# A selective-scan block with experts on one core: the residue of B and C moved to GpSimd, and the order of four smaller things changed

## What was changed

GpSimd takes the residue of B and C, in float32 from bcrow, of which ScalarE now copies 64 rows in place of 32; VectorE took it from the bank. dt_product no longer waits for the residue. Two of the eight h1 copies are made inside ScalarE's stretches with other tables, ahead of its next table load (at n == 2, and within exps at n == 7). VectorE's shared_gate and its additions to x come behind the scans of their step. Before the loop GpSimd works out dt and dtu half by half, and SyncE stores and spreads them in that order; in the loop the first half of dtu waits for the first half of dt alone.

```diff
--- before.py
+++ after.py
@@ -129,7 +129,7 @@
         seq = [sb(f"seq{k}", [P, HIST + T]) for k in range(2)]
         S = [sb(f"S{k}", [3 * BC, T], bf16) for k in range(2)]
         Rm = sb("Rm", [2 * BC, T])
-        bcrow = sb("bcrow", [BC, T])
+        bcrow = sb("bcrow", [2 * BC, T])
         dtr = sb("dtr", [RANK, T])
         sp4 = sb("sp4", [P, 4 * HALF * T])
         absx, relx, expx, onex = (sp4[:, k * HALF * T:(k + 1) * HALF * T].rearrange("p (h t) -> p h t", h=HALF)
@@ -332,6 +332,7 @@
         PIECE_AT = ((-4, -2, 0, 2, 4, 6, 8, 10), (-2, 0, 2, 4, 6, 8, 10, 12), (-2, -1, 2, 3, 6, 7, 9, 10))
         FETCH_AT = ((0, 0, 1, 2, 3, 4, 6, 7), (0, 1, 2, 3, 4, 5, 7, 8), (0, 0, 2, 3, 4, 5, 6, 7))
         H1_OUT = (3, 5, 7, 9, 11, 13, 15, 17)
+        H1_INSIDE = (0, 3)
         GATED_AT = (0, 2, 4, 6, 8, 10, 12, 14)
         Y_OUT = (1, 5, 9, 12)
 
@@ -456,7 +457,6 @@
             for h in range(HALF):
                 store_dt(0, 0, h)
                 spread_dt(0, 0, h)
-            for h in range(HALF):
                 store_dtu(0, 0, h)
                 spread_dtu(0, 0, h)
 
@@ -609,8 +609,8 @@
                 if n in (7, 8):
                     h = n - 7
                     if h == 0:
-                        pool.wait_ge(f_dt, HALF * (g + 1))
                         pool.wait_ge(f_u, 2 * g + 2)
+                    pool.wait_ge(f_dt, HALF * g + h + 1)
                     pool.tensor_tensor(dtu[:, h, :], dt[:, h, :], u[k][:, h, :], ALU.mult).then_inc(f_dtu, 1)
 
             def newton(g, stat, st_sem, y2_sem, nw_sem):
@@ -647,6 +647,12 @@
                     done = pool.tensor_tensor(sview[:, a], cview[:, a], rview, ALU.mult)
                 done.then_inc(f_seq, 1)
 
+            def residue(g, k):
+                pool.wait_ge(f_hi, g + 1)
+                pool.wait_ge(f_cr, g + 1)
+                after(pool, f_mid, g)
+                pool.tensor_tensor(Rm[:, :], bcrow[:, :], S[k][0:2 * BC, :], ALU.subtract).then_inc(f_res, 1)
+
             def low_part(g, k):
                 pool.wait_ge(f_mid, g + 1)
                 pool.tensor_tensor(S[k][0:BC, :], Rm[0:BC, :], S[k][0:BC, :], ALU.subtract).then_inc(f_lo, 1)
@@ -686,10 +692,11 @@
             history(1, 1, False)
             newton(1, st, f_st, f_y2, f_nw)
             sequence(1, 1)
+            residue(0, 0)
             low_part(0, 0)
+            for n in (3, 4, 7, 5, 6, 8):
+                softplus_tail(n, 0, 0)
             front_centre(2, 0, 2)
-            for n in range(NS):
-                softplus_tail(n, 0, 0)
 
             def batch(b, first, last):
                 for j in range(JC):
@@ -710,6 +717,8 @@
                         pool.tensor_tensor(hC[m], hs[:, (NS * j + n) % HRING, :, :],
                                            Cs[k][:, n % NPH // 2, :].unsqueeze(1).to_broadcast([P, HALF, T]),
                                            ALU.mult).then_inc(m_hC, 1)
+                        if front and n == 0:
+                            residue(g + 1, 1 - k)
                         if front1 and n == 1:
                             newton(g + 2, st, f_st, f_y2, f_nw)
                         if front1 and n == 2:
@@ -822,7 +831,8 @@
                 nsc.activation(dtr[:, :], M0[RK:RK + RANK, 0:T], ACT.Copy).then_inc(f_rank, 1)
                 nsc.activation(S[k][:, :], M0[0:3 * BC, 0:T], ACT.Copy).then_inc(f_hi, 1)
                 after(sc, f_cst, 16 * g)
-                nsc.activation(bcrow[:, :], M0[0:BC, 0:T], ACT.Copy).then_inc(f_cr, 1)
+                after(sc, f_res, g)
+                nsc.activation(bcrow[:, :], M0[0:2 * BC, 0:T], ACT.Copy).then_inc(f_cr, 1)
 
             def bc_mid(g, k):
                 sc.wait_ge(f_res, g + 1)
@@ -836,7 +846,7 @@
                 nsc.activation(relx[:, h, :], (M0, M1)[h][:, 0:T], ACT.Relu, bias=db[:, h:h + 1])\
                    .then_inc(f_abs, 1)
 
-            def exps(g, with_exp=None, with_ln=None):
+            def exps(g, with_exp=None, with_ln=None, shared_group=None):
                 sc.wait_ge(f_abs, 2 * g + 2)
                 after(sc, m_dts, 16 * HALF * g)
                 after(sc, m_dtus, 16 * HALF * g)
@@ -851,6 +861,8 @@
                     with_ln()
                 sc.wait_ge(f_one, g + 1)
                 nsc.activation(onex[:, :, :], onex[:, :, :], ACT.Copy, bias=-1.0).then_inc(f_e1, 1)
+                if shared_group is not None:
+                    h1_copy(shared_group, H1_INSIDE[1], E1)
                 exp_and_ln()
 
             def square(g, cen_done, sq_done, src, dst, var_done):
@@ -1003,7 +1015,7 @@
                         if not first:
                             G, phase = group_of(b, j), j % GC
                             for q in range(PH):
-                                if phase == H1_OUT[q] // NS and n == H1_OUT[q] % NS:
+                                if q not in H1_INSIDE and phase == H1_OUT[q] // NS and n == H1_OUT[q] % NS:
                                     h1_copy(G, q, E1)
                         if n == 2:
                             if front:
@@ -1011,6 +1023,8 @@
                             silu_z(g, k)
                             if not first and j % GC == 1:
                                 shared_silu(group_of(b, j))
+                            if not first and j % GC == 0:
+                                h1_copy(group_of(b, j), H1_INSIDE[0], E1)
                             exp_and_ln()
                         if front and n == 4:
                             bc_hi(g + 1, 1 - k)
@@ -1026,7 +1040,7 @@
                             rows_copy(g - 3, 1 - k, M1)
                         if front and n == 7:
                             abs_relu(g + 1, 0)
-                            exps(g + 1)
+                            exps(g + 1, shared_group=group_of(b, j) if not first and j % GC == 0 else None)
                         if front and n == 8:
                             bc_mid(g + 1, 1 - k)
                         if front and n == 12:
@@ -1148,15 +1162,6 @@
                 nv.tensor_tensor(dst, xchunk(b, j), ps.unsqueeze(1).to_broadcast([P, RR, CP]),
                                  ALU.subtract).then_inc(done, 1)
 
-            def residue(g, k):
-
-                v.wait_ge(f_hi, g + 1)
-                v.wait_ge(f_cr, g + 1)
-                v.wait_ge(f_rank, g + 1)
-                after(v, f_mid, g)
-                after(v, f_lo, g)
-                nv.tensor_tensor(Rm[:, :], M0[0:2 * BC, 0:T], S[k][0:2 * BC, :], ALU.subtract).then_inc(f_res, 1)
-
             def shared_gate(G, q, ps):
                 v.wait_ge(e_sil, G + 1)
                 v.wait_ge(e_ps, 3 * PH * G + PH + q + 1)
@@ -1195,7 +1200,6 @@
                 last = nv.tensor_copy(w2p[:, r * IK * P:(r + 1) * IK * P].rearrange("p (k m) -> p k m", k=IK),
                                       hs_all[:, 0:IK * C].rearrange("p (k m r) -> p r k m", k=IK, r=RR)[:, r, :, :])
             last.then_inc(s_w2p, 1)
-            residue(0, 0)
             v.wait_ge(s_setup, SETUP + 5)
             nv.tensor_tensor(tkR, TB[0:2 * BC, 4:5], tkS[0:2 * BC, :], ALU.subtract).then_inc(s_setup, 1)
             v.wait_ge(s_setup, SETUP + 7)
@@ -1251,15 +1255,6 @@
                         after(v, m_h, i)
                         nv.tensor_tensor(dBu[1], dtuR[:, h * NQ + c + 1, :], Bq[:, 0:T], ALU.mult).then_inc(m_dBu, 1)
 
-                        if front and n == 1:
-                            residue(g + 1, 1 - k)
-                        if not first and j % GC == 1 and n in GATED_AT:
-                            shared_gate(group_of(b, j), GATED_AT.index(n), E1)
-                        if not first and j % GC == 2 and n in Y_OUT:
-                            r = Y_OUT.index(n)
-                            v.wait_ge(e_ps, 3 * PH * group_of(b, j) + 2 * PH + 2 * r + 2)
-                            xv = xgroup(b - 1, j // GC, r)
-                            nv.tensor_tensor(xv, xv, E1, ALU.add).then_inc(e_y, 1)
                         v.wait_ge(m_dA, i + 1)
                         after(v, m_hC, i - HRING + 1)
                         after(v, m_carry, NPAIR * g + (n - HRING) // 2 + 1)
@@ -1269,6 +1264,13 @@
                             scan = nv.tensor_tensor_scan(hs[:, m, e, :], dA[(NS * j + n) % AHEAD][:, e, :],
                                                          dBu[e], init, ALU.mult, ALU.add)
                             scan.then_inc((m_h0, m_h)[e], 1)
+                        if not first and j % GC == 1 and n in GATED_AT:
+                            shared_gate(group_of(b, j), GATED_AT.index(n), E1)
+                        if not first and j % GC == 2 and n in Y_OUT:
+                            r = Y_OUT.index(n)
+                            v.wait_ge(e_ps, 3 * PH * group_of(b, j) + 2 * PH + 2 * r + 2)
+                            xv = xgroup(b - 1, j // GC, r)
+                            nv.tensor_tensor(xv, xv, E1, ALU.add).then_inc(e_y, 1)
             batches(v, batch)
             back_variance(NCH - 2, M1[:, 0:CP])
```

(1 more changed line is left out.)

## The program it belongs to

```python
# x: (4, 512, 24, 24) float32
x = x + conv(_ln_c(x))                  # pixel shuffle by 2, then the scan below on 2,304 + 1 tokens
t = _to_tokens(x)
t = t + ffn(_ln_t(t))                   # 8 experts, 2 a token, and one shared expert
# conv, for one sequence: 256 inner channels, 16 states
x_dbl = einsum('bld,ed->ble', u, x_proj_w)
dt, Bm, Cm = split(x_dbl, [8, 24], axis=-1)
dt = softplus(einsum('blr,dr->bld', dt, dt_proj_w) + dt_proj_b)
def step(h, inputs):
    dt_t, B_t, C_t, u_t = inputs
    h = exp(dt_t[:, :, None] * A) * h + (dt_t * u_t)[:, :, None] * B_t[:, None, :]
    return h, einsum('bdn,bn->bd', h, C_t)
# shared expert: (silu(x @ sw1) * (x @ sw3)) @ sw2
```

## Baseline

| what | value |
|---|---|
| time, median of 3 | 2,363.06 us |
| the profiled execution: time, span | 2,365.38 us, 2,363.6 us |
| busy over the whole span: TensorE, VectorE, ScalarE, GpSimd | 90%, 55%, 44%, 52% |
| busy from 203 to 252 us (49 us, first image): TensorE, VectorE, ScalarE, GpSimd | 35.60, 48.24, 39.51, 47.83 us |
| busy from 638 to 686 us (48 us, first chunk of an image) | 37.96, 39.70, 34.95, 38.13 us |
| busy from 880 to 928 us (48 us) | 45.48, 47.16, 37.81, 46.57 us |
| VectorE's waits for TensorE's pieces ahead of shared_gate, 100 to 1,200 us | 6.5 us in 7 |
| granted clock of TensorE in these three stretches | 0.86, 0.86, 0.96 |

### One profiled run, no edit

One profiled execution on the slowest core, in us unless ns is written; L12 is line 12 of the kernel. 1 busy time (PEld: TensorE's weight loads), 2 busy tenths in 40 slices (PEclk: granted clock), 3 DMA queues, 4 the chain that ended last, 5 costly groups with the idle time before them and its releaser, 6 DMA issues.

```text
span 2363.6 us, 30197 instructions
## 1 busy us (share of the span) xinstructions
PE 2116.5 (90%) x8172; PEld 1141.4 (48%) x8173; DVE 1298.8 (55%) x2036; ACT 1038.7 (44%) x2114; POOL 1219.8 (52%) x1132
## 2 busy tenths in 40 slices
PE   5667778989889899898878999999999999999995
PEld 4223335555555555555446844444444444444443
DVE  2799999999989999999983411111111111111112
ACT  3787788877778777887732111101101101101100
POOL 3699998999889999899870001111111111111110
PEclk8678789999989999999989999999999999999996
DMA  5555655556545565555635231413132313141116
GB/s 191 145 143 142 160 141 139 145 136 155 149 129 137 143 155 144 142 144 140 159 93 197 90 120 19 132 27 125 26 93 61 130 27 126 24 133 22 23 22 169
DMA packets 156887, 271.71 MB, mean 115 GB/s; under 512 B 16800, under 2 KB 103944, under 8 KB 154192
## 3 DMA queue, kind: packets, MB, share of 16 engines
q1 hardware_dynamic: 147120, 247.61, 36.5%
q0 software_dynamic: 9632, 22.55, 5.2%
HBM read 222.58 MB, written 51.71 MB: 116 GB/s over the span
## 4 chain that ended last, share of the span: by engine, by line
PE 56%; issue 11%; ACT 10%; DVE 8%; POOL 8%; DMA 6%; SPq 1%; POOLq 0%; ACTq 0%; DVEq 0%
PE pair L1836 21%; PE single L1848 13%; PE pair L1557 7%; DVE WALL L1269 6%; POOL WALL L710 4%; DMA u<-xrows,gix 3%; PE pair L1563 3%; ACT WALL L993 2%; PE single L1475 2%; PE pair L1676 2%; ACT L796 1%; DMA WALL<-yrows 1%; POOL sp L608 1%; PE single L1512 1%; PE pair L1819 1%
## 5 line engine op out<-in xcount | busy, mean ns | idle before, releaser
L710 POOL TENSOR_TENSOR WALL<-WALL 128x768 f32<-128x768 f32 x384 | 694.6, 1814 | 50.9 <-DVE WALL L1269 39.3
L1269 DVE TENSOR_TENSOR_SCAN WALL<-WALL,carry,pair 128x384 f32<-128x384 f32 x640 | 610.2, 992 | 0.0
L1836 PE MATMUL pair<-WALL,zz 128*128 x1376 | 597.8, 592 | 2.0 <-ACT zz L1093 1.1
L993 ACT ACTIVATE WALL<-WALL,AnR 128x384 f32<-128x384 f32 x768 | 425.3, 605 | 48.1 <-DVE WALL L1269 32.6
L771 POOL DMA_INDIRECT yrows<-sp,aix x43 | 68.9, 1601 | 688.7 <-ACT sp L1105 671.0
L1836 PEld LDWEIGHTS pair<-WALL,zz 128*128 128x128 f32 x1376 | 258.1, 190 | 311.0 <-issue 311.0
L1423 DVE SCALAR_TENSOR_TENSOR sp<-XA,tab,pair 128x512 f32<-128x512 f32 x86 | 64.3, 747 | 567.0 <-ACT XA L1099 567.0
L1557 PE MATMUL pair<-XA,WALL 128*128 128x288 f32 x1024 | 298.1, 442 | 48.3 <-ACT XA L908 39.9
L1848 PE MATMUL single<-WALL,sp 128*128 x688 | 303.1, 593 | 2.7 <-issue 1.5
L1099 ACT ACTIVATE XA<-pair 128x512 f32<-128x512 f32 x86 | 51.4, 597 | 577.6 <-PE pair L1836 577.6
L1557 PEld LDWEIGHTS pair<-XA,WALL 128*128 128x128 f32 x1024 | 205.0, 205 | 127.3 <-issue 43.6
(11 more groups left out here) (262 smaller groups left out, 2261.2 us busy)
## 6 DMA issues: line engine op xcount, KB each, us to landing
WALL<-dtd SPq DMA_DIRECT2D x384, 192.0 KB, 3.9
WALL<-in_L_ffn_w_dram SPq DMA_DIRECT2D x24, 2048.0 KB, 13.8
WALL<-wsd SPq DMA_DIRECT2D x144, 256.0 KB, 3.2
WALL<-crows SPq DMA_DIRECT2D x96, 192.0 KB, 4.1
dtd<-sp SPq DMA_DIRECT2D x96, 192.0 KB, 2.8
WALL<-wsd SPq DMA_DIRECT2D x16, 768.0 KB, 4.6
X<-in_x_dram SPq DMA_DIRECT2D x4, 1152.0 KB, 6.5
xrows<-rows SPq DMA_DIRECT2D x24, 192.0 KB, 2.8
```

Source lines behind the costliest of these rows:

```text
L710: pool.tensor_tensor(hC[m], hs[:, (NS * j + n) % HRING, :, :], Cs[k][:, n % NPH // 2, :].unsqueeze(1).to_broadcast([P, HALF, T]), ALU.mult ...
L993: a = nsc.activation(dA[(NS * j + n) % AHEAD][:, e, :], dtR[:, h * NQ + c + e, :], ACT.Exp, scale=AnR[:, c + e, h, q:q + 1])
L1269: scan = nv.tensor_tensor_scan(hs[:, m, e, :], dA[(NS * j + n) % AHEAD][:, e, :], dBu[e], init, ALU.mult, ALU.add)
L1836: last = mm(bank[2 * w + q][:, :], xT[k][:, r, :], WALL[:, ds(off + (w * RR * I + r * I + q * 512), 512)], start=(r == 0), stop=(r == RR - 1))
```

## A guess before measuring

It took VectorE's scans to set the loop's pace, with GpSimd next and TensorE nearly full. Terms 5 + 9 + 4 + 6 = 24 us less gave 2,339 us, set at 2,341 for GpSimd possibly taking back more; range 2,322 to 2,359.

## Measured

Run time went down by 0.93%.

| kernel | median | runs | ratio to before, 95% interval |
|---|---|---|---|
| before | 2,363.03 us | 2,360.93 to 2,366.53 | |
| changed | 2,339.89 us | 2,339.76 to 2,346.51 | 0.9907 [0.9886, 0.9928] |

A forecast was written before the change was run, and what follows sets the result against it.

The forecast's parts named there:

- The residue: Scan loop, 24 chunks: VectorE loses 0.55 us each and 12.8 us of bcrow waits, GpSimd gains about 0.90 us each; net 5 us.
- The first image, which it was said may lose a little: First image's chunks, where nothing else stalls VectorE: the residue's move to GpSimd may lose a little there; no size given.
- The h1 copies: Scan loop, two copies ahead of a table load: about half of VectorE's 21.4 us wait for B's spread returns, 9 us.
- The gating and the y additions: Scan loop, behind the scans: waits for TensorE's pieces (6.5 and 10.0 us) mostly end, capped by GpSimd's load; 4 us.
- The start: Ahead of the loop: dtu's first half stored second, not third, so one store-and-wait (57.51 to 64.00 us) goes; 6 us.
- GpSimd as the next limit: Scan loop: GpSimd, busy 46.6 of 48 us, comes next after VectorE, so what VectorE loses is not gained in full.
- The strongest way to the other side: Whole kernel: GpSimd becomes the limit, later gating costs TensorE waits, only the start's 6 us gained; 2,374 us; slower 0.08.

## Review

### Why the prediction was right

The main cause of the 23 us is in three side changes and not in the one that gives the change its name. Taken back one at a time from the changed kernel, by differences of ratios: the gating and y additions behind the scans are worth 12 us, the earlier work on dt and dtu ahead of the loop 7 us (9.8 by the trace, 10 by the medians), the two h1 copies ahead of a table load 4 us (8.6 at the start of the last chunk), and the residue's move to GpSimd about -5 us, not told apart from nothing. By the ratios, each uncertain by some 6 us, these make 18 us; by the starts of the last chunk (15.5, 9.8, 8.6 and -0.2 us) they make 34, against 25.5 measured. How far the parts overlap is therefore not settled. Their order is: the four kernels with one part taken back, timed together, took 2,355.9, 2,350.0, 2,346.7 and 2,337.8 us. What each of the three would have given alone, added to the kernel before, no run shows. The total of 24 us that was forecast was right, but its four terms were not all of the right size. Their errors cancel, so that it came within 1 us is in part luck.

**The residue (5 us gained, it was said).** This step failed. The sum let VectorE's saving outweigh GpSimd's load. With this part alone the kernel before went to 2,363.41 us, ratio 0.9995 [0.9985, 1.0005]; with this part alone put back, the changed kernel went from 2,339.89 to 2,337.84 us. What the move takes out of VectorE (0.55 us a chunk, and the waits for ScalarE's copy bcrow) reappears, because these waits were never the residue's own: ScalarE reaches its copies late, and VectorE then waits at the gating, at y, or at the spread of B. With the residue on VectorE it waited 29.1 us there and 7.4 us at the gating and y; with it on GpSimd, 40.6 us at the gating and y. The 0.90 us that the subtraction costs on GpSimd were rightly priced: 0.90 us were measured. The first image, which it was said may lose a little, took 1.4 us longer, but that is not shown to be the residue's doing: with the move alone it took 270.9 us against 271.4 before. The last chunk of that image took 48.57 us in the changed kernel and 46.98 in the one with the gating put back, which had the residue on GpSimd too. In the first, eight matmuls of TensorE took 5.00 us at a granted clock of 0.55, and in the second 2.85 us at 1.00.

**The h1 copies (9 us).** Right in its mechanism, and in its size at the start of the last chunk (8.6 us); the times show 4 to 7 us. TensorE's 4.39 us wait for the fourth piece's copy became 0.52 us, and VectorE's wait for the spread of B that came to 21.4 us in all is gone from the list. But the forecast missed the two large numbers behind its small one: 23 us are won in the chunks that make h1 (48.6 to 44.7 us each), and 14 us are lost again in the gating chunks behind them (48.6 to 51.0 us).

**The gating and the y additions (4 us).** The term was too small by a factor of three: 12 us. It was read from VectorE's waits of before, 6.5 us at the gating and 10.0 us at y. With the gating alone put back ahead of the scans, the waits at the gating are 34.7 us; behind the scans they are 22.1 us, since the scans use the time in which TensorE finishes the piece. So the rest of the change had made this step dearer. A part of that comes from the residue: its move alone took the waits at the gating from 6.5 to 16.6 us. Whether the remainder is due to the shorter h1 chunks is not shown. A wait list of the kernel before doesn't price a step that another part of the same change makes critical.

**The start (6 us).** The mechanism was right and the term was a little small: the loop's first multiplication came 9.8 us earlier. The forecast counted only the store-and-wait of 6.5 us that leaves SyncE's queue. GpSimd also begins its softplus 3.8 us earlier (46.69 in place of 50.50 us), as it no longer subtracts the mean of the third chunk first. With the old order ahead of the loop put back alone, the first multiplication comes at 72.17 us in place of 63.56. The remaining 1.2 us or so come with the residue: moved alone, it gives 72.42 us in place of 73.38.

**GpSimd as the next limit.** Right in the first image and in part behind it, and a likely reason that the gains don't add up in the loop. GpSimd was busy for 47.56 of 48.57 us in the first image's last chunk. One more subtraction of 0.90 us in every chunk made the 23 chunks ahead of the last 11.6 us longer, out of some 20. So GpSimd sets the length of some chunks and has a share in that of others, by a path over ScalarE: its centring comes late, ScalarE's square waits for it (54.4 us before, 100.5 us after, and still 84.2 us with the residue back on VectorE), ScalarE is late with the copy dtr, TensorE's dt_product and the piece behind it are late, and VectorE waits 2.92 us for that piece. The strongest way to the other side that was named had GpSimd's 0.9 us paid in half of the chunks (11 us), 6 us of new waits of TensorE for the later gating, and nothing from the h1 copies. Its first part is of the size that the added subtraction cost. The others did not come: TensorE waited for the gating for 1.4 us in all (1.5 before), and the copies gave their gain. What remains open is how much of the gating chunks' 51.0 us is owed to GpSimd and how much to ScalarE's own order (two table loads and the silu of all of h1 in one row there); no run moved these alone.

### What to carry to other kernels

When several engines are within a few per cent of full, moving an instruction off the fullest to the next one can be worth nothing by itself, as here (ratio 0.9995 [0.9985, 1.0005]); look for the in-order queue in which something short stands behind something long. A wait that an instruction shows need not go when the instruction is moved, if its releaser is late: here it came up again at the next thing that hangs on that releaser. And price each part of a combined change in the kernel that the other parts leave behind, not in the kernel before.

### What the runs showed of the hardware

GpSimd's subtraction took 0.90 us for 64 rows and for 32 rows of 384 elements, to float32 and to bfloat16 alike; ScalarE's copy of 64 rows took 0.47 us and that of 32 rows 0.46 us. So widening bcrow from 32 to 64 rows cost 0.01 us a chunk. ScalarE's table loads took 1.28 us each, and in 99 of 101 the next instruction started 0.01 to 0.02 us behind their end. In the last chunk of the first image TensorE's granted clock, a mix of its two levels of 1.2 and 2.4 GHz, was 0.82 of full speed before (165 matmuls, busy 36.20 of 46.14 us) and 0.75 after (166 matmuls, busy 39.86 of 48.57 us). It doesn't go by the chunk's length alone: with the residue's move alone this chunk took 47.45 us at 0.86, with TensorE busy for 36.0 us. It does change what the same matmuls take: eight with Wu in this chunk took 5.00 us at 0.55 and 2.85 us at 1.00, in two kernels with the same instructions there.
